# Top-2 experts computed on sorted token-expert pairs instead of on all tokens

## The edit

The two choices of each token become 2,048 pairs of token and expert. Two matmuls (with a triangle and with ones) and a chain of VectorE operations give each pair a slot, with each expert's slots rounded up to blocks of 128, at most 23 blocks. GpSimd scatters 16 tiles of rows (128 features and the number of the pair's row) to the slots in device memory, and they are read back as in the earlier sublayer. For each block VectorE copies the expert's 128x1024 weights from a start read from memory to one of three staging buffers, TensorE transposes the rows, makes four 128x128 hidden chunks and multiplies them back, and GpSimd scatters the 128 result rows to the rows of the pairs. Four DMAs read the first and second results in token order, and VectorE adds them, times their gates. The start of the slots is zeroed, and the row numbers are stored, by two DMAs much earlier.

```diff
+BLOCKS3 = (2 * TOK + NE3 * (P - 1)) // P
+WIDE3 = 2 * NF3 + 4
...
+        staged_w = [cap[:, 0].rearrange("p b k -> p (b k)"), cap[:, 1].rearrange("p b k -> p (b k)"),
+                    Q[:, :, :, :].rearrange("p a c q -> p (a c q)")[:, 0:2 * NF3]]
+        XK = WO[:, :, :, :, :].rearrange("p a b c n -> p (a b c n)")[:, 0:MT * (P + 1)].rearrange("p (t n) -> p t n", t=MT)
+        H3 = [pairs[:, 1 + i, :] for i in range(3)]
+        total_y = YF[:, :].rearrange("p (t n) -> p t n", t=MT)
+        back_rows = [X1, HT[:, :, :].rearrange("p (t b) k -> p t (b k)", t=MT)]
...
+            def slots_in(slots, blocks):
+                for i, (a, b) in enumerate(BATCHES):
+                    rows = pr[:, :, :, :, :].rearrange("p z i b k -> p (z i) (b k)")
+                    home = rows[:, a:b, :] if b <= 16 else sm[:, 0:2, :].rearrange("p z (i n) -> p (z i) n", n=P)[:, a - 16:b - 16, :]
+                    sp.dma_start(home, slots[a * P:b * P, 0:P].rearrange("(i p) n -> p i n", p=P)).then_inc(xg_in[min(i, 1)], 16)
+                sp.dma_start(token_of[:, 0:blocks].unsqueeze(2), slots[:, P:P + 1].rearrange("(i p) n -> p i n", p=P),
+                             allow_slow_non_contiguous=True).then_inc(token_in, 16)
+
             sp.wait_ge(scattered, 16 * MT)
...
+            sp.wait_ge(scattered, 16 * MT * 3)
+            slots_in(slots3_x, BLOCKS3)
+            sp.wait_ge(y_stored, 16 * (BLOCKS + BLOCKS3))
+            for hh in range(2):
+                for k in range(2):
+                    a = k * (TOK + BLOCKS * P) + HALF * hh
+                    sp.dma_start(back_rows[k][:, NT * hh:NT * hh + NT, :],
+                                 back3_y[a:a + HALF, :].rearrange("(t p) n -> p t n", p=P)).then_inc(rel_back[2 * hh + k], 16)
...
-                def up(i):
-                    hh, e = TOP2[i]
-                    for c in range(4):
-                        mm(fill(4 + c % 2, h3_ready)[:, :], w1_w[:, e, c * P:(c + 1) * P], half(XT, hh),
-                           start=True, stop=True).then_inc(h3_full, 1)
-
-                def down_(i):
-                    hh, e = TOP2[i]
-                    pe.wait_ge(h3_ready, 4 * i + 4)
-                    h = G if i % 2 == 0 else sm
-                    ps = fill(2 + i % 2, o3_used)
-                    for t in range(NT):
-                        for c in range(4):
-                            last = mm(tile(ps, t), tile(h[:, c, :], t), w2_w[:, e, c, :],
-                                      start=(c == 0), stop=(c == 3))
-                    last.then_inc(o3_full, 1)
-
-                pe.wait_ge(e3_in, 16 * 10)
-                up(0)
                 pe.wait_ge(one_ready, 3)
+                due(slot_ready)
+                ps = fill(7, slot_ready)
+                chosen = one[:, :, :].rearrange("p t (k e) -> p e k t", k=2)
+                ps = ps[:, 0:2 * P].rearrange("p (i e k t) -> p i e k t", i=2, e=NE3, k=2)
+                mm(ps[:, 0, :, :, :], tri[:, :], chosen, start=True, stop=True)
+                mm(ps[:, 1, :, :, :], ones[:, :], chosen, start=True, stop=True).then_inc(rank_full, 1)
+                pe.wait_ge(one_ready, 4)
                 for hh in range(2):
                     ps = fill(hh, choice_ready)
                     for t in range(NT):
...
                     for t in range(NT):
                         last = mm(tile(ps, t), tile(gT, NT * hh + t), w("e3.b2")[0:NE3, :], start=True, stop=True)
                     last.then_inc(b2_full, 1)
-                for i in range(1, len(TOP2) + 1):
-                    if i < len(TOP2):
-                        up(i)
-                    down_(i - 1)
+                def take(j):
+                    first = j < BATCHES[0][1]
+                    pe.wait_ge(xg_in[0 if first else 1], 32 if first else 32 * (len(BATCHES) - 1))
+                    pe.transpose(fill(j % 2, xe_ready)[:, 0:P], XG[j], ident).then_inc(xe_full, 1)
+                def up(j):
+                    pe.wait_ge(xe_ready, BLOCKS + j + 1)
+                    pe.wait_ge(staged, j + 1)
+                    ps = fill(2 + j % 2, h3_ready)
+                    for c in range(4):
+                        last = mm(tile(ps, c), tile(staged_w[j % 3], c), XE[j % 4], start=True, stop=True)
+                    last.then_inc(h3_full, 1)
+                def down_(j):
+                    pe.wait_ge(h3_ready, j + 1)
+                    ps = fill(4 + j % 2, block_ready)
+                    for c in range(4):
+                        last = mm(ps[:, 0:P], tile(H3[j % 3], c), tile(staged_w[j % 3], 4 + c), start=(c == 0), stop=(c == 3))
+                    last.then_inc(block_full, 1)
+                for i in range(BLOCKS3 + 3):
+                    for lag, work in ((3, down_), (1, up), (0, take)):
+                        if 0 <= i - lag < BLOCKS3:
+                            work(i - lag)
...
+                def copied(j):
+                    if j >= 4:
+                        act.wait_ge(h3_full, j - 3)
+                    act.wait_ge(xe_full, BLOCKS + j + 1)
+                    act.copy(XE[j % 4], bank[j % 2][:, 0:P]).then_inc(xe_ready, 1)
+                def gelus(j):
+                    if j >= 3:
+                        act.wait_ge(block_full, BLOCKS + j - 2)
+                    act.wait_ge(h3_full, j + 1)
                     for c in range(4):
-                        if i >= 2 and c == 0:
-                            act.wait_ge(o3_full, i - 1)
-                        act.wait_ge(h3_full, 4 * i + c + 1)
-                        act.activation(h[:, c, :], bank[4 + c % 2][:, :], ACT.Gelu,
-                                       bias=w("e3.b1", 4 * e + c, 4 * e + c + 1)).then_inc(h3_ready, 1)
+                        last = act.activation(tile(H3[j % 3], c), tile(bank[2 + j % 2], c), ACT.Gelu, bias=b1s[:, j % 3, c:c + 1])
+                    last.then_inc(h3_ready, 1)
+                for t in range(MT):
+                    act.copy(XB[:, t, :], X[:, t, :]).then_inc(xs_ready, 1)
                 act.wait_ge(lg_ready, 3)
                 act.activation(col[:, 4, :], col[:, 3, :], ACT.Exp).then_inc(score_ready, 1)
-                gelus(0)
+                for t in range(MT):
+                    act.copy(XK[:, t, 0:P], X[:, t, :]).then_inc(xs_ready, 1)
                 for hh in range(2):
                     act.wait_ge(choice_full, hh + 1)
                     act.copy(half(gT, hh), bank[hh][0:NE3, :]).then_inc(choice_ready, 1)
-                for i in range(1, len(TOP2)):
-                    gelus(i)
+                for i in range(BLOCKS3 + 2):
+                    for lag, work in ((2, gelus), (0, copied)):
+                        if 0 <= i - lag < BLOCKS3:
+                            work(i - lag)
...
+                choose_first(two8, l8, NE3, w("down8")).then_inc(one_ready, 1)
+                dve.wait_ge(one_ready, 3)
                 tt(col[:, 3, :], col[:, 0, :], col[:, 2, :], ALU.subtract).then_inc(lg_ready, 1)
+                dve.memset(newrow[:, 1:NE2:2, 0:1], 1.0).then_inc(init_dve, 1)
+                ts(XK[:, :, P].bitcast(I32), XB_id[:, :, P].bitcast(I32), float(TOK + BLOCKS * P), None, ALU.add).then_inc(init_dve, 1)
+                dve.wait_ge(init_dve, 3)
+                dve.wait_ge(rank_full, 2)
+                upto, count = bank[7][:, 0:P], bank[7][:, P:2 * P]
+                flat = lambda v: v.rearrange("p a b -> p (a b)")
+                by_e = lambda v: v.rearrange("p (e m) -> p e m", e=NE3)
+                total, more, place = flat(sig[:, :, :]), flat(two[:, :, :])[:, 0:NE3 * MT], flat(tmp[:, :, :])
+                need, until, base = blk[:, 0, :], blk[:, 1, :], blk[:, 2, :]
+                link(dve.tensor_tensor_scan(total, flat(newrow[:, :, :]), count, 0.0, ALU.mult, ALU.add))
+                link(tt(by_e(more), bc(by_e(total)[:, :, 2 * MT - 1], [P, NE3, MT], 2), bc(full8[:, :], [P, NE3, MT], 1), ALU.is_gt))
+                link(dve.tensor_reduce(need, by_e(more), AX.X, ALU.add))
+                link(dve.tensor_tensor_scan(until, ones[:, 0:NE3], need, 0.0, ALU.mult, ALU.add))
+                link(tt(base, until, need, ALU.subtract))
+                link(stt(by_e(total), bc(base, [P, NE3, 2 * MT], 2), float(P), by_e(total), ALU.mult, ALU.add))
+                link(tt(place, total, count, ALU.subtract))
+                link(tt(place, place, upto, ALU.add))
+                by_ekt = place.rearrange("p (e k t) -> p e k t", e=NE3, k=2)
+                link(tt(by_ekt, by_ekt, one[:, :, :].rearrange("p t (k e) -> p e k t", k=2), ALU.mult))
+                link(dve.tensor_reduce(slotf[:, :], by_e(place).rearrange("p e m -> p m e"), AX.X, ALU.add))
+                ts(slot3[:, :], slotf[:, :], -1.0, None, ALU.add).then_inc(slot_ready, 1)
+                over = PM[:, :, :, :].rearrange("p a b q -> p (a b q)")[:, 0:BLOCKS3 * NE3].rearrange("p (j e) -> p j e", e=NE3)
```

(114 more changed lines are left out.)

3 lines of the change are left out of this document (removed).

## The program it belongs to

```python
logits = xt @ Wg.T
topk_logits, topk_idx = jax.lax.top_k(logits, TOP_K)        # TOP_K = 2, N_EXPERTS = 8
w = jax.nn.softmax(topk_logits, axis=-1)
gates = jnp.zeros((T, N_EXPERTS), xt.dtype).at[rows, topk_idx].add(w)
h = jax.nn.gelu(jnp.einsum('th,ehi->tei', xt, W1) + b1, approximate=False)
o = jnp.einsum('tei,eih->teh', h, W2) + b2
y = jnp.einsum('te,teh->th', gates, o)
...
x = _layernorm(x + _L3_ffn_ref(x, ...), axis=-1)            # the kernel's output
```

## Where the time went without the edit

| what | before |
|---|---|
| median of 3 runs | 900.95 us (893.62 to 903.18) |
| the profiled execution | span 904.6 us |
| PE busy in the span | 785.5 us (87%) |
| DVE, ACT, POOL busy | 572.4, 464.0, 405.1 us |
| chain that ended last | PE 62%, DVE 18%, POOL 7% |
| last tile's features ready for the last sublayer | 766.2 us |
| its logits and the choice of both experts, from there | 7.1 us |
| last sublayer, from there to the end | 138.4 us |

### Profiler output for the unedited kernel

The page is one execution under the profiler, slowest core; times in us unless marked ns, Lnnn a source line. Parts: engine busy times, 40 slices in busy tenths (PEclk is TensorE's granted clock), DMA queues, the critical chain, the costliest instruction groups (busy, mean ns, idle before and its releaser), DMA issues.

```text
span 904.6 us, 21435 instructions
## 1 busy us (share of the span) xinstructions
PE 785.5 (87%) x8139; PEld 563.6 (62%) x8139; DVE 572.4 (63%) x1514; ACT 464.0 (51%) x1088; POOL 405.1 (45%) x556
## 2 busy tenths in 40 slices
PE   6997977899989979999779987399579997899996
PEld 2675744767867767876357765155456775566665
DVE  5647869898798656886689783223488895211212
ACT  2215647588787636766248663044167573333331
POOL 3129736677566432443268750335666673000101
PEclk9558888799999997999859995689699997799998
DMA  8017000000000000000090000300155700000000
GB/s 315 2 39 218 3 1 1 1 1 2 2 2 1 2 1 2 3 3 3 2 279 3 3 3 1 91 25 35 45 187 164 212 3 3 1 1 0 4 9 13
DMA packets 35571, 38.02 MB, mean 42 GB/s; under 512 B 8736, under 2 KB 26528, under 8 KB 34960
## 3 DMA queue, kind: packets, MB, share of 16 engines
q1 hardware_dynamic: 34480, 34.61, 12.8%
q0 software_dynamic: 992, 2.04, 0.6%
HBM read 28.37 MB, written 8.27 MB: 41 GB/s over the span
## 4 chain that ended last, share of the span: by engine, by line
PE 62%; DVE 18%; POOL 7%; issue 6%; ACT 4%; DMA 2%; SPq 0%; DVEq 0%; POOLq 0%; ACTq 0%
PE bank L1003 7%; PE bank L1013 6%; PE bank L783 6%; PE bank L804 5%; PE bank L792 4%; PE bank L963 3%; PE bank L701 3%; PE bank L819 3%; PE bank L873 2%; DVE pairs L1525 2%; PE bank L694 2%; POOL rstd L1763 2%; PE bank L850 2%; DVE pairs L1521 2%; PE bank L759 1%
## 5 line engine op out<-in xcount | busy, mean ns | idle before, releaser
L1762 POOL TENSOR_SCALAR veps<-mv 128x1 f32<-128x1 f32 x112 | 27.0, 241 | 238.2 <-DVE mv L1410 238.0
L1791 POOL TENSOR_TENSOR sm<-sm,mx 128x512 f32<-128x512 f32 x80 | 83.9, 1052 | 43.5 <-DVE mx L1475 42.9
L1118 ACT COPY pT<-bank 128x512 f32<-128x512 f32 x112 | 65.5, 585 | 41.2 <-PE bank L792 39.8
L1113 ACT ACTIVATE pr<-sm 128x512 f32<-128x512 f32 x112 | 70.2, 632 | 24.0 <-POOL sm L1791 23.2
L792 PE MATMUL bank<-W,pr 128*128 128x128 f32 x448 | 73.7, 289 | 7.7 <-ACT pT L1118 6.3
L1786 POOL TENSOR_TENSOR pairs<-KS,quad 128x512 f32<-128x512 f32 x56 | 60.1, 1075 | 39.1 <-ACT KS L1095 39.1
L1696 DVE SCALAR_TENSOR_TENSOR XB_id<-bank,QM,XB_id 128x128 f32<-128x128 f32 x64 | 18.0, 345 | 93.8 <-PE bank L1013 93.8
L783 PE MATMUL bank<-pairs,Q 64*128 64x256 f32 x448 | 71.0, 439 | 2.3 <-DVE sm L1472 0.9
L1763 POOL TENSOR_TENSOR rstd<-veps,W 128x1 f32<-128x1 f32 x112 | 65.2, 582 | 9.3
L1003 PE MATMUL bank<-XT,big 128*128 128x512 f32 x128 | 66.0, 644 | 2.5 <-ACT G L1260 2.5
L804 PEld LDWEIGHTS bank<-VX,pT 64*64 64x64 f32 x3584 | 60.2, 139 | 12.3 <-issue 6.6
(11 more groups left out here) (303 smaller groups left out, 1933.8 us busy)
## 6 DMA issues: line engine op xcount, KB each, us to landing
big<-gup SPq DMA_DIRECT2D x4, 1024.0 KB, 9.4
rel_scratch<-G SPq DMA_DIRECT2D x16, 256.0 KB, 2.8
W<-small SPq DMA_DIRECT2D x1, 3206.5 KB, 12.0
big<-early SPq DMA_DIRECT2D x2, 1557.0 KB, 8.5
big<-down SPq DMA_DIRECT2D x8, 256.0 KB, 8.9
QM<-rel_scratch SPq DMA_DIRECT2D x16, 128.0 KB, 2.8
PM<-rel_scratch SPq DMA_DIRECT2D x16, 128.0 KB, 2.7
big<-e3w SPq DMA_DIRECT2D x2, 1024.0 KB, 7.6
```

What stands on the lines that cost most here:

```text
L1113: act.activation(pr[:, u % 2, 4 * h:4 * h + 4, :, :].rearrange("p g b k -> p b g k"), sm[:, 2 * (u % 2) + h, :].rearrange("p (b g k) -> p ...
L1118: act.copy(pT[:, u % 2, 4 * h:4 * h + 4, :], bank[BK[f"tu{h}"]][:, :].rearrange("p (h n) -> p h n", h=4)).then_inc(pt_ready, 1)
L1791: tt(v, v, bc(mx[:, slot, :], [P, 8, S], 2), ALU.subtract).then_inc(pcentered, 1)
```

## Timing with the edit

The edit saved 3.0% of the run time.

The kernel after takes 872.29 us (median of 4 runs, 869.26 to 873.39), the kernel before in the same comparison 899.75 us (median of 4, 893.62 to 903.18). The ratio is 0.970, with a 95% interval of 0.966 to 0.974: 27.5 us less. 877 us was predicted, between 866 and 895.

A forecast was written before the change was run, and what follows sets the result against it. TensorE was taken as the limit where the change acts (114.1 us, all removed); first block near 804, blocks to 857, then 4, 4 and 15 us to near 880 instead of 904.6: 877 us on the median, between 866 and 895.

The forecast's parts named there:

- TensorE sets the pace of the blocks, some 2.1 us each: In the new sublayer's blocks: TensorE needs two times 0.93 us and a transpose, about 2.1 us; other engines' work hidden.
- 53 us from the first block to the last result: In the new sublayer: 23 blocks take 53 us, to 857; the earlier sublayer needs 48.5 us, cold start included.
- Routing and sending: the first block starts 37.8 us after the last features: Ahead of the blocks: routing 7 and 5 us from 766.2, 16 scatters 20, landing 2.4, reading back 2.9, to near 804.
- The last result, its scatter and the reading back 8 us: Behind the blocks: last result copy, scatter and landing add 4 us, reading back 4 us.
- Sums, norms and store 15 us: At the kernel's end: weighted sums, norms and store of both halves take 15 us against 8 before, ending near 880.
- Half the clock through all blocks, 922 us: In the blocks: short dependent steps halve TensorE's clock, about 4 us a block; held unlikely, 0.08 for slower by over 1%.

## Looking back

### Why the prediction was right, and where a step missed

The main cause: the expert sublayer at the end of the kernel was bound by TensorE, 114.1 us at a granted clock of 0.99. Sorting sends each token to two experts instead of eight (23 blocks of 128 rows instead of 8 times 1,024), and TensorE's busy time for the whole sublayer falls from 127.5 to 59.3 us. The sublayer, from the last tile's features to the end, falls from 138.4 to 110.9 us, by 27.5 us, and the medians by as much (899.75 to 872.29 us). That the gain is made there and not ahead of it was tested: with only the two early DMAs of the change put into the kernel before, it takes 0.999 of its time (0.994 to 1.004).

- **TensorE sets the pace of the blocks, some 2.1 us each.** Right, and a little better: 1.90 us, eight records in 0.89 us twice and a transpose in 0.11, with TensorE busy 38.07 of 38.07 us at clock 1.00. VectorE's copy (0.69 to 0.94 us), ScalarE's four Gelus (1.15 us) and the scatter (0.95 us) stay hidden behind it. With the weights staged for three blocks only, the time stays (ratio 0.972 against 0.970) and so does the time of a record, 0.111 us: the staging by VectorE costs nothing in the steady blocks. With two of four matmuls back left out of every block a block takes 1.68 us and the sublayer 7.3 us less.
- **53 us from the first block to the last result.** 51.5 us were measured (795.25 to 846.76), cold start included: the clock is 0.50 up to 806.2 us, and the first groups of eight records take 2.04 us instead of 0.89.
- **Routing and sending: the first block starts 37.8 us after the last features.** 36.1 us measured. The scatters start 11.9 us after the features, as forecast; 16 of them at 1.26 us, landing and reading back take 24.2 us.
- **The last result, its scatter and the reading back 8 us.** 5.7 us: the landing of 2.23 us runs from the start of the last scatter, and had been added to the scatter's own 1.26 us; the reading back took 2.93 us, and not 4. The same double count explains most of the 1.7 us ahead of the first block.
- **Sums, norms and store 15 us.** The term that was too small, 17.5 us, though not for its sums and norms: from the reading back to the landing of the last row of the result it is 13.4 us (852.50 to 865.9), with four additions of 1.1 us (one for each half and choice) on VectorE and the norms of the second half behind the last of them. Then the span goes on for 4.1 us, against 0.9 in the kernel before, until GpSimd has finished the closing instruction of its queue. That takes 6.42 us instead of 3.23, after 70 scatters instead of 31; with 8 of the 70 left out it takes 5.76. The forecast had no term for it.
- **Half the clock through all blocks, 922 us.** Did not come: 0.50 in the first 11 us, then 1.00.

The sum of the differences, 1.7 and 1.5 and 2.3 us less and 2.5 more, is the 3 us by which the sublayer is shorter than forecast (110.9 against 113.8).

The other thing that the prediction had no term for is the reading of the 23 starts of weights into VectorE's registers, 16.7 us, in which the profile records no work of it. That it cost little was luck for the forecast: the scatters beside it took as long, and the first matmul of a block waits 1.28 us for it. With the starts fixed in the program the sublayer takes 2.1 us less, with 8 scatters instead of 16 it takes 3.6 us less, and with both 12.6 us less; up to the first matmul of a block that is 1.0, 2.9 and 10.8 us. So of the 68 us that TensorE saves, what is given back ahead of the blocks lies on two paths at once, and shortening one alone gains little.

The rest of the 68 us, 40.7, went into time in which TensorE has nothing to do: 51.5 us of the new sublayer, against 10.9 of the old one (8.0 of them sums, norms and store). By the windows of the profile after these are 18.6 us of sending and reading back, 17.5 us of sums, norms, store and the end of the program, 7.1 us of routing, 6.2 us at the last block and 2.1 us in the first blocks. The half clock of the first blocks is not among them: it is inside the 59.3 us, where 37 records take 8.8 us, against 0.111 us each at full clock.

### What to carry to other kernels

When dense matmuls become sorted blocks, add up the stretch ahead of the first block on every engine, register reads included: 16 scatters at 1.26 us and 23 reads at 0.73 us ran beside each other here, and only removing work from both shortened the sublayer much (12.6 us together, 2.1 and 3.6 us alone). Look behind the last store too: the scatters came back there as a closing wait, 3.2 us longer here than before. In the steady blocks compare the busy time of each engine in that window, not in the span: a copy that is on nobody's path (20 of 23 left out, no change) is not worth work, while TensorE at 38.07 of 38.07 us is. And compare the same stretch in both profiles, as the same work ahead of it here shifted by up to 12.5 us between executions.

### What the runs showed of the hardware that was not expected

Reading a register from a tile in SBUF is slow and shows up only as a gap in the busy time: 23 reads by VectorE took 16.73 us in the kernel after (0.73 us each), 15.82 and 16.13 us in two others with all 16 scatters, and 13.83 us (0.60 us each) with 8 scatters left out, so that the others were over 1.7 us after the reading began. The scatters beside them hardly slow each read: in the kernel after 15 reads start between 779.6 and 788.4 us, one every 0.63 us, while scatters run all the time, against one every 0.61 us with the 8 scatters over. The longer time lies in the four reads from 788.4 to 793.6 us, 5.2 us together, and why these wait is not shown.

GpSimd's queue ends the program with a closing instruction that takes longer the more scatters it has issued. The views of its source line show it in the kernel before (31 scatters), in the kernel after (70) and with 8 scatters left out (62), with the duration in ns and the start in us:

```profile
L344 POOLq DRAIN  x1: 3230/3230/3230, 901.2 to 901.2; - x1
...
L348 POOLq DRAIN  x1: 6415/6415/6415, 863.4 to 863.4; - x1
...
L348 POOLq DRAIN  x1: 5762/5762/5762, 856.0 to 856.0; - x1
```

That is 0.08 us for each scatter, between 31 and 62 as between 62 and 70, and all eight kernels have one of these three durations. In the kernel after it is the last thing the span waits for.

VectorE's 128x1024 float32 copies and GpSimd's scatters hinder one another. In the timeline of the kernel after:

```profile
820.30 0.95 POOL L1943 DMA_INDIRECT back_y<-pT,token_of  x1 [0.96 <-DVE pT L1774]
820.87 0.88 DVE L1770 COPY Q<-big 128x1024 f32 x1
...
827.97 1.30 POOL L1943 DMA_INDIRECT back_y<-pT,token_of  x1 [0.96 <-DVE pT L1774]
...
828.46 0.69 DVE L1770 COPY cap<-big 128x1024 f32 x1
```

A copy takes 0.69 us while GpSimd rests, and a scatter 0.95 us while VectorE copies nothing. Of the 18 copies that overlap a scatter in the blocks of this kernel, 17 start 0.51 to 0.73 us after the scatter began. They take 0.73 to 0.94 us, all ending 0.50 to 0.52 us behind the scatter, which keeps its 0.95. The other one starts 0.49 us after its scatter, keeps its 0.69, and the scatter takes 1.30. In the kernel with half of the matmuls back left out 14 copies start 0.14 to 0.21 us ahead of a scatter and keep their 0.69 us (once 0.70), and these scatters take 1.32 to 1.38 us. With 20 copies left out all scatters of results take 0.96 us. So a copy that starts up to about 0.5 us into a scatter keeps its time, and behind that the scatter keeps its own.

The Trainium skill, in SBUF — State Buffer, section "SBUF: two separate sides", says that VectorE and GpSimd share a pair of SBUF ports under an exclusive lock, that whichever starts first holds it for its whole instruction, and that a float32 `tensor_copy` within SBUF keeps GpSimd from writing the descriptors of its DMAs. That one of the two waits for the other agrees with this case's traces, which show the delays and not the ports: a copy that comes late ends at a fixed distance behind the scatter, whenever it started. That the first to start wins does not hold for the first half of a scatter: the one at 827.97 us began 0.49 us ahead of the copy, and it was the scatter that took longer (1.30 us against 0.95).
